# Gated delta-rule layer: the gate's activation before the values' silu, the square behind the table load, and two small operations moved

## The edit

ScalarE: the order of the activations of an item was silu of queries and keys, silu of values, square, gate, table load; it is now silu of queries and keys, gate, silu of values, table load, square. The norm's epsilon term: VectorE computes Epq, the sums of squares of the queries times 128e-6, in an operation of its own behind Sse, and out_norm reads that instead of folding the factor into ScalarE's Ln. Bk (a bias term for the last tokens of the convolution) is computed on VectorE, behind `squares`, instead of GpSimd, and GpSimd's wait ahead of it becomes one for the tails of the same group of the chunk before.

```diff
--- before.py
+++ after.py
@@ -171,7 +171,8 @@
         AT = sb("AT", [P, GROUPS, GH, P])
         Gz = sb("Gz", [P, GROUPS, GH, P])
         Sq = sb("Sq", [P, 2 * GK, P])
-        Sse = sb("Sse", [P, GROUPS, 2 * GK])
+        Sse = sb("Sse", [P, 2 * GK])
+        Epq = sb("Epq", [P, GROUPS, GK])
         Lnk = sb("Lnk", [P, GK])
         Rki = sb("Rki", [P, GK])
         HG = sb("HG", [P, 4 * GH])
@@ -257,10 +258,10 @@
             kn_done=1, vs_done=1, xi_done=LEVELS, qg_done=2, z_done=2, lnf_done=1, fr_done=1, coT_done=1,
             xt_done=LEVELS, sq_done=1, lnr_done=1, oq_done=1,
 
-            tails_done=2, convqk_done=TAPS, convv_done=TAPS, sse_done=1, kkq_done=1, hg_done=4, parts_done=5,
+            bk_done=1, tails_done=2, convqk_done=TAPS, convv_done=TAPS, sse_done=1, epq_done=1, kkq_done=1, hg_done=4, parts_done=5,
             q_done=LEVELS + 1, tt_done=1, r_done=2, o_done=2, s_done=2, so_done=1, vv_done=1, core_done=1, acc_done=1,
 
-            h_done=5, bk_done=1, neg_done=1, at_done=1, kd_done=2, base_done=BASE_STEPS,
+            h_done=5, neg_done=1, at_done=1, kd_done=2, base_done=BASE_STEPS,
 
             ln_out=16, lc_in=16, xs_out=32, xs_seen=1, xb_in=32,
         )
@@ -888,15 +889,15 @@
             def activated(f):
                 tables("silu")
                 silu(f, 0)
+                gate(f)
                 silu(f, 1)
+                tables("exp and ln")
                 square_qk(f)
-                gate(f)
-                tables("exp and ln")
 
             def key_norm(f):
                 act.wait_ge(sem["sse_done"], at("sse_done", f))
                 act.wait_ge(sem["hg_done"], at("hg_done", ahead(f, -1)))
-                op(Lnk[:, :], Sse[:, f[1], 1:2 * GK:2], ACT.Ln).then_inc(sem["lnk_done"], 1)
+                op(Lnk[:, :], Sse[:, 1:2 * GK:2], ACT.Ln).then_inc(sem["lnk_done"], 1)
                 act.wait_ge(sem["lnk_done"], at("lnk_done", f))
                 op(Rki[:, :], Lnk[:, :], ACT.Exp, scale=0.5).then_inc(sem["rki_done"], 1)
 
@@ -962,7 +963,7 @@
 
             def out_norm(w):
                 act.wait_ge(sem["vv_done"], at("vv_done", w))
-                op(Vl[:, :], Vv[:, :], ACT.Ln, scale=RMS_EPS * P).then_inc(sem["lnf_done"], 1)
+                op(Vl[:, :], Vv[:, :], ACT.Ln).then_inc(sem["lnf_done"], 1)
                 act.wait_ge(sem["lnf_done"], at("lnf_done", w))
                 op(Fr[:, :], Vl[:, :], ACT.Exp, scale=-0.5).then_inc(sem["fr_done"], 1)
 
@@ -1150,6 +1151,12 @@
                     last = stt(y, bank[:, i, 0:P - shift], Cv[:, g * TILES + tile, n:n + 1], y, ALU.mult, ALU.add)
                 last.then_inc(sem[done], 1)
 
+            def ended(f):
+                t, g = f
+                dve.wait_ge(sem["tails_done"], at("tails_done", ahead(f, -1)))
+                ts(Bk[:, :].unsqueeze(2), Cv[:, g * TILES:(g + 1) * TILES, TAPS + 1:TAPS + 2],
+                   Cf[:, LAST:LAST + chunks].unsqueeze(2)[:, t, :], None, ALU.mult).then_inc(sem["bk_done"], 1)
+
             def tails_out(f, half):
                 t, g = f
                 dve.wait_ge(sem["h_done"], at("h_done", f))
@@ -1176,7 +1183,9 @@
             def squares(f):
                 dve.wait_ge(sem["ss_full"], at("ss_full", f))
                 dve.wait_ge(sem["lnk_done"], at("lnk_done", ahead(f, -1)))
-                ts(Sse[:, f[1], :], bXT[:, 0:2 * GK], L2_EPS, None, ALU.add).then_inc(sem["sse_done"], 1)
+                ts(Sse[:, :], bXT[:, 0:2 * GK], L2_EPS, None, ALU.add).then_inc(sem["sse_done"], 1)
+                dve.wait_ge(sem["sse_done"], at("sse_done", f))
+                ts(Epq[:, f[1], :], Sse[:, 0:2 * GK:2], RMS_EPS * P, None, ALU.mult).then_inc(sem["epq_done"], 1)
 
             def mask_q(v, l):
                 dve.wait_ge(sem["q_full"], at("q_full", v, l + 1))
@@ -1230,8 +1239,8 @@
                 dve.wait_ge(sem["oq_done"], at("oq_done", w))
                 nc.vector.tensor_reduce(Ss[:, :], CoT[:, :, :], AX.X, ALU.add).then_inc(sem["so_done"], 1)
                 dve.wait_ge(sem["so_done"], at("so_done", w))
-                stt(Vv[:, :].rearrange("p (a b) -> p a b", a=GK), Ss[:, :].rearrange("p (a b) -> p a b", a=GK), 1.0 / (P * RMS_EPS * P),
-                    Sse[:, g, 0:2 * GK:2].unsqueeze(2).to_broadcast([P, GK, GH // GK]), ALU.mult, ALU.add).then_inc(sem["vv_done"], 1)
+                stt(Vv[:, :].rearrange("p (a b) -> p a b", a=GK), Ss[:, :].rearrange("p (a b) -> p a b", a=GK), 1.0 / P,
+                    Epq[:, g, :].unsqueeze(2).to_broadcast([P, GK, GH // GK]), ALU.mult, ALU.add).then_inc(sem["vv_done"], 1)
 
             def gated(w):
                 if isinstance(w[0], int) and w == (0, 0):
@@ -1374,6 +1383,8 @@
                     experts(t - 1, "D", 0)
                 if front:
                     squares(f)
+                if new:
+                    ended(a)
                 if state:
                     refined(w)
                 if post:
@@ -1481,9 +1492,7 @@
                 c = Cv[:, g * TILES:(g + 1) * TILES, :]
                 old = Tails[:, g, :, :]
                 wide = lambda n, k: c[:, :, n:n + 1].to_broadcast([P, TILES, k])
-                pool.wait_ge(sem["tails_done"], at("tails_done", ahead(f, -1)))
-                tt(Bk[:, :], c[:, :, TAPS + 1:TAPS + 2].rearrange("p a b -> p (a b)"),
-                   Cf[:, LAST:LAST + chunks].unsqueeze(2)[:, t, :].to_broadcast([P, TILES]), ALU.mult).then_inc(sem["bk_done"], 1)
+                pool.wait_ge(sem["tails_done"], at("tails_done", (t - 1, g)))
                 pool.wait_ge(sem["convqk_done"], at("convqk_done", ahead(f, -1)))
                 pool.wait_ge(sem["convv_done"], at("convv_done", ahead(f, -1)))
                 tt(Hd[:, :, :], old, wide(0, 3), ALU.mult).then_inc(sem["h_done"], 1)
```

## What the kernel has to compute

```python
mixed = hidden_states @ Wqkv.T + bqkv
z = hidden_states @ Wz.T + bz
...
x = mixed.transpose(0, 2, 1)
y = lax.conv_general_dilated(x, conv_w[:, None, :], (1,), [(KCONV - 1, 0)], ...) + conv_b[None, :, None]
mixed = jax.nn.silu(y).transpose(0, 2, 1)
q, k, v = ...                          # 8, 8 and 16 heads of 128
q = _l2norm(q) * DK ** (-0.5)          # x * rsqrt(sum(x * x) + 1e-6)
k = _l2norm(k)
...
def step(state, inp):
    q_t, k_t, v_t, g_t, b_t = inp
    state = state * jnp.exp(g_t)[..., None, None]
    kv_mem = jnp.einsum('bhk,bhkv->bhv', k_t, state)
    delta = (v_t - kv_mem) * b_t[..., None]
    state = state + k_t[..., None] * delta[:, :, None, :]
    out = jnp.einsum('bhk,bhkv->bhv', q_t, state)
    return (state, out)
_, outs = lax.scan(step, state0, (qt, kt, vt, gt, bt))
core = outs.transpose(1, 0, 2, 3)
var = jnp.mean(core * core, axis=-1, keepdims=True)
core = core * lax.rsqrt(var + RMS_EPS) * norm_w * jax.nn.silu(zg)
```

## Where the time went without the edit

| | |
|---|---|
| time, median of 3 | 3367.41 us (3362.74 to 3368.62) |
| profiled execution: time, span | 3368.62 us, 3366.8 us |
| granted TensorE clock | 0.988 |
| PE busy | 3195.7 us, 95% |
| DVE busy | 2689.2 us, 80% |
| ACT busy | 2413.2 us, 72% |
| POOL busy | 2173.0 us, 65% |
| table loads of ACT | 257, 1283 ns each |
| chain that ended last | PE 52%, POOL 15%, ACT 13%, issue 9%, DMA 6%, DVE 5% |

### Profiler output for the unedited kernel

The page is one execution under the profiler, slowest core; times in us unless marked ns, Lnnn a source line. Parts: engine busy times, 40 slices in busy tenths (PEclk is TensorE's granted clock), DMA queues, the critical chain, the costliest instruction groups (busy, mean ns, idle before and its releaser), DMA issues.

```text
span 3366.8 us, 76971 instructions
## 1 busy us (share of the span) xinstructions
PE 3195.7 (95%) x23968; PEld 2835.4 (84%) x23968; DVE 2689.2 (80%) x8464; ACT 2413.2 (72%) x5922; POOL 2173.0 (65%) x5508
## 2 busy tenths in 40 slices
PE   4999999999999999999999999999999999999996
PEld 3888888888888888888888888888888888888885
DVE  4788888888888888878888888888878888887874
ACT  3777777777777777777777777777777777777762
POOL 3766666666666666666666666666666666666660
PEclk8999999999999999999999999999999999999997
DMA  4111111111111111111111111111111111111110
GB/s 182 37 46 38 44 40 34 39 48 38 37 45 38 38 45 41 36 45 38 38 39 47 36 35 47 38 38 46 39 34 45 41 38 45 40 34 42 44 36 11
DMA packets 424112, 144.75 MB, mean 43 GB/s; under 512 B 211168, under 2 KB 421664, under 8 KB 423200
## 3 DMA queue, kind: packets, MB, share of 16 engines
q1 hardware_dynamic: 423712, 139.83, 15.9%
HBM read 93.11 MB, written 46.66 MB: 42 GB/s over the span
## 4 chain that ended last, share of the span: by engine, by line
PE 52%; POOL 15%; ACT 13%; issue 9%; DMA 6%; DVE 5%; SPq 0%; POOLq 0%; ACTq 0%; DVEq 0%
PE bF L473 7%; PE bB L647 5%; POOL Tp L1574 5%; PE bQ L546 4%; POOL Tp L1581 3%; PE bXT L559 3%; ACT L849 3%; PE bB L732 2%; DMA DL<-Ln 2%; DMA Cb<-DL 2%; PE bS L606 2%; PE bB L719 2%; ACT Y L866 2%; PE bF L484 2%; PE bD L607 2%
## 5 line engine op out<-in xcount | busy, mean ns | idle before, releaser
L1150 DVE SCALAR_TENSOR_TENSOR Y<-bF,Cv,Y 128x127 f32<-128x127 f32 (+2 forms) x3072 | 852.2, 339 | 8.0 <-ACT Y L866 3.2
L473 PE MATMUL bF<-XnT,Wqkv 128*128 128x128 f32 x4096 | 532.2, 277 | 0.5 <-ACT XnT L985 0.5
L473 PEld LDWEIGHTS bF<-XnT,Wqkv 128*128 128x128 f32 x4096 | 505.8, 194 | 9.6 <-issue 2.1
L866 ACT ACTIVATE Y<-bF,Cv 128x128 f32<-128x128 f32 x1024 | 383.4, 455 | 105.4 <-PE bF L473 105.4
L936 ACT ACTIVATE XiT<-bXT 128x512 fp32r<-128x512 f32 x384 | 229.0, 596 | 300.5 <-PE bXT L559 296.1
L1581 POOL TENSOR_TENSOR Tp<-Tp 32x64 f32<-32x64 f32 (+2 forms) x768 | 360.7, 470 | 60.2
L1185 DVE TENSOR_TENSOR Qi<-bQ,Cf 128x512 fp32r<-128x512 f32 x384 | 262.9, 685 | 99.5 <-PE bQ L546 98.6
L849 ACT ACT_TABLE_LOAD x257 | 329.7, 1283 | 5.4 <-PEq L1665 0.7
L559 PEld LDWEIGHTS bXT<-Qi,Xi 128*128 128x128 f32 x1536 | 222.9, 192 | 117.8 <-issue 88.6
L559 PE MATMUL bXT<-Qi,Xi 128*128 128x128 f32 x1536 | 300.4, 318 | 13.8 <-DVE Qi L1185 2.3
L1574 POOL TENSOR_TENSOR Tp<-Yb,Tm 32x64 f32<-32x64 f32 (+1 forms) x384 | 277.4, 722 | 30.1
(11 more groups left out here) (233 smaller groups left out, 9241.8 us busy)
## 6 DMA issues: line engine op xcount, KB each, us to landing
DL<-Ln SPq DMA_DIRECT2D x128, 256.0 KB, 2.2
XiT<-DX SPq DMA_DIRECT2D x128, 256.0 KB, 2.8
Xi<-DX SPq DMA_DIRECT2D x128, 256.0 KB, 3.2
DX<-Yb SPq DMA_DIRECT2D x256, 32.0 KB, 1.9
Xf<-x SPq DMA_DIRECT2D x32, 128.0 KB, 3.1
Wqkv<-wqkv SPq DMA_DIRECT2D x4, 1024.0 KB, 17.3
Cb<-DL SPq DMA_DIRECT2D x128, 32.0 KB, 1.9
Xr<-x SPq DMA_DIRECT2D x32, 128.0 KB, 3.2
```

What stands on the lines that cost most here:

```text
L473: last = mm(bank[:, i, :], Wqkv[:, k, c:c + P], XnT[:, k, :], start=(k == 0), stop=(k == KT - 1))
L866: last = op(Y[:, tile, :], bank[:, i, :], ACT.Identity, scale=c[:, TAPS - 1:TAPS], bias=c[:, TAPS:TAPS + 1])
L1150: last = stt(y, bank[:, i, 0:P - shift], Cv[:, g * TILES + tile, n:n + 1], y, ALU.mult, ALU.add)
```

## On the chip

Run time went up by 0.51%.

The changed kernel takes 3385.2 us (median of 5, 3382.34 to 3385.74), the kernel before 3367.98 us in the same runs: ratio 1.0051, 95% interval 1.0036 to 1.0065. It is 17 us, or half a per cent, slower. The granted TensorE clock was 0.988 in both profiled executions, so the clock does not account for the difference.

What follows compares the result with a forecast made beforehand. The prediction took TensorE, 95% busy and running its queue nearly without pause, as the bound. 3367 + 19 (late square) + 5 (VectorE), less some reabsorbed in later waits, gave about 3386 us, range 3362 to 3406.

Steps and rivals of the forecast that it cites:

- the late square: ScalarE, behind the table load: the square ends near 1662.4 us, wanted by TensorE at 1662.0, about 0.4 us late.
- 64 items at 0.3 us: TensorE's in-order queue loses part of the square's lateness: 64 items x 0.3 us, about 19 us.
- the half that was forecast: Of eight items looked at, about half have the square late by 0.3 to 0.45 us, others 0.1 to 0.2 to spare.
- the gate's wait: ScalarE: the gate, moved ahead of the values, waits about 0.5 us for its input Gz in the item examined.
- the prediction's own example: The item around 1658 us: gate waits about 0.5 us, square ends about 0.4 us late for TensorE's sums of squares.
- VectorE's operations: Two operations of 0.16 us per item before copy Tt: hidden in 97 items, about 5 us lost over the other 31.
- nothing back from GpSimd: GpSimd loses a 0.2 us operation and a wait, but that is idle time anyway, so no gain.
- The prediction's other way: Square in time nearly everywhere, GpSimd delivering decayed keys and Ln 0.1 us earlier per item: 12 us faster, 3355; faster: chance 0.2.
- the 5 us taken off as reabsorbed: In the sum: some of the 19 and 5 us is reabsorbed in later waits, giving about 3386 us.

## Afterwards

### Why the prediction was right in sum, and where its steps were off

**The main cause.** The time rose from 3367.98 to 3385.2 us because ScalarE's new order of activations, with the square of queries and keys behind the table load and the gate ahead of the values' silu, makes TensorE wait for that square: 35.0 us in 87 of 128 items, from 0.4 us in one. The order alone, put into the kernel before, gave 3382.25 against 3366.9 us, 15 us slower. Either of its two moves alone made a smaller loss: the square behind the table load 3371.27 us against 3366.9 us (ratio 1.0018), the gate ahead of the values' silu 3372.79 us against 3366.24 us (ratio 1.0024).

**Right: the late square.** The prediction held that with a table load of 1.28 us and another activation ahead of it, the square would come late for the sums of squares, which TensorE starts right after a projection, and that TensorE, which takes its queue in order, loses a part of that wait. The trace after shows the wait, and with only the square put back ahead of the load, in the changed kernel, it shrank to 2.1 us in 3 items and the time to 3371.7 us.

**Off: how many and how much, in opposite directions.** It reckoned 64 items at 0.3 us, 19 us. In truth 87 items waited 0.4 us each. Before, the square ended 1.6 us before TensorE's sums of squares started in two of the four places that an item can have in a chunk, and 2.3 us before in the other two. The new order made it end 1.9 us later (from 1.67 to 3.61 us after the first silu's start, medians), too late in the two places with 1.6 us, the half that was forecast. In one of the others the gate's wait came on top (4.29 us, so 2.6 us later), and there 22 of 32 items were late too: that is the place of the prediction's own example, which it had 0.4 us late. But more than half of the 35 us was no loss, because TensorE would have stood still a little later in the same item. Its weight loads waited 49.5 us for the square, 0.7 us before, and in exchange no longer for Xi, ScalarE's copy of the inverse (12.0 us before) and 27.2 us less at the transpose that stands behind the keys' copy Kn and the exponents' parts (from 40.1 to 12.9 us). With 5.7 us more for Tt, VectorE's copy ahead of the next solve (7.3 to 13.0 us), what remains is 15 us. With the square alone moved, TensorE's matmuls waited 25.9 us for it and the kernel lost only 4 to 6 us.

**Missed: how the gate acts.** The prediction counted the gate's wait only as a later square in one item. It has two more effects. In the profiled execution with the late square alone, the typical chunk lost 0.46 us on the way to its first place and won back 0.47 us between its second and third; with the gate moved too, the square was late in that third place as well and nothing came back, so that the typical chunk grew from 101.62 to 102.16 us (by 0.05 us with the late square alone). The times over all executions don't confirm that the two cost more together: each alone they cost 0.18% and 0.24%, both together 0.42%. And with the gate alone moved, the square was in time by 0.9 us and the kernel still lost 6.6 us: ScalarE stood at the gate for 26.0 us in 21 items, 6.9 us in 2 before, and what stood behind it came later, the silu of the values, the load and the copy Xi. In one place of four TensorE's matmuls on Xi started 0.11 us later after the sums of squares, 3.5 us over the kernel. That is what the traced execution was longer by (span 3370.3 against 3366.8 us); the rest of the 6.6 us between the medians stays open.

**Not borne out: VectorE's operations.** Forecast were 5 us more for two small operations ahead of VectorE's copy Tt. With these and the changes on GpSimd alone, and ScalarE's old order, the kernel took 3363.66 us against 3366.9 us (ratio 0.9992, 0.9982 to 1.0001): no loss. The operations were sized well against the forecast 0.16 us each, 0.17 us in the median for Epq and 0.22 us for Bk, and Tt did come later: TensorE's weight loads waited 17.3 us for it, from 7.3. The step that failed took that delay as lost; TensorE's queue then waited 9.0 us less for the keys' copy Kn (21.7 from 30.7 us).

**Right: nothing back from GpSimd.** It lost 32 us of work and waited longer instead, ahead of its decayed product Ln 123.2 us from 98.2. It also waited longer for Lnk, ScalarE's logarithm of the keys' sums, 316.3 us from 297.8, but that comes with ScalarE's order: with the new order alone it was 318.9 us, with the old order and all the rest of the change 291.1 us. The prediction's other way, a gain of some 12 us by GpSimd's shorter chain, asked for a square in time; with the square in time and the shorter chain the kernel was 3 us faster, and whether that is a gain is open, since the interval reaches past 1.

**The sum** was right, 3386 us against 3385.2 us, but that it came within 1 us is luck. The terms, 3367 + 19 + 5, make 3391 us; the 5 us taken off as reabsorbed were not worked out. ScalarE's part was forecast at 19 us and measured at 15, the rest of the change at 5 and measured at -3, and all together measured at 17, 5 us more than these two add up to; that gap is within the uncertainty of the three ratios (0.10 to 0.15% each, 3 to 5 us).

### What to carry to other kernels

Before an operation is moved behind a fixed delay such as a table load, read for each place in the period how long before its use its result is ready (here 1.6 to 2.3 us, against a move of 1.9 us, or 2.6 us where another wait came on top), and follow a new wait on through the queue: what it replaces further on has to be taken off, here more than two thirds of the 48.8 us by which the weight loads' wait for the square grew. A delay that is won back later in the period may not be when a second one stands where it was won back, as the typical chunks suggest here (0.05 and 0.11 us alone, 0.54 us together), though the measured times could not separate this from a plain sum; so run the parts alone and in pairs, and repeat them until their intervals are smaller than the effect. A wait put early in an in-order queue delays everything that stands behind it, not only the product one has in mind.

### What the runs showed of the hardware that was not expected

A small operation on VectorE can take as long as a large one on GpSimd that started just before it. Timeline of the kernel before:

```profile
1147.90 1.51 POOL L1574 TENSOR_TENSOR Tp<-Yb,Tm 32x512 f32<-32x512 f32 x1
1147.92 1.52 DVE L1332 TENSOR_SCALAR Wd<-Pr,Wsum 128x16 f32<-128x16 f32 x1
```

Wd has 16 elements per partition and takes 0.233 us at the least, but 1.505 us in the median, and in this row it ends 0.03 us after GpSimd's operation. In 23 of its 32 instances it starts 0.01 to 0.44 us after a GpSimd operation of 1.5 us and ends 0.03 to 0.04 us after it, whatever the start; the other nine, one of them with nothing on GpSimd beside it, take 0.23 to 0.24 us. In the kernel after, Epq, of 2 elements, takes 0.168 us in the median and 0.997 us at the most. The Trainium skill, "SBUF — State Buffer", Who interferes with whom, has VectorE and GpSimd share a pair of SBUF ports, which a `tensor_scalar` in a two-port mode and a GpSimd operation hold in turn for a whole instruction; the ends of these rows agree with that, while no run here took the GpSimd operation away or shows the mode.
